# Recommendation tower on one core: first products moved among the last lookups, embeddings of two tiles spread in plain fp32, zeros multiplied at the start

## The diff under test

Products of tile 0's first slots go between the last lookup rounds, and tile 1's first product goes before its other products' waits; x0 loads and scratch data change places in the ring of buffers. Tiles 0 and 1 are copied whole into `emb_full` and spread by one plain fp32 product each instead of two products of halves; they have no `e_low`. Tile 1 is turned and its first slots spread in rounds 14 and 17. Tiles up to 4 have both parts turned and spread within the tile before; only from tile 5 on is the second part split within its own tile. Setup steps move to other rounds. The first table and the first ids are fetched on ScalarE's DMA queue, and TensorE begins with 18 products of a zeroed tile.

```diff
 XRING = 9
 PRODS = 4
-PROD_AT = (0, 3, 1, 2)
+PROD_AT = (3, 0, 1, 2)
...
 HOTS_BEFORE = [sum(CHUNKS_OF[i] for _, i in ROUNDS[:r]) for r in range(NR + 1)]
-CUT_ROUND, W_ROUND, W1_ROUND = 2, 4, 8
-M_ROUND, MC_ROUND, E_ROUND = W_ROUND + 3, W_ROUND + 5, 12
+W_ROUND, W1_ROUND = 5, 5
+M_ROUND, MC_ROUND, E_ROUND = W_ROUND + 3, W_ROUND + 5, 11
 NRAW = 2
 NIDS = 8
 X_ROUND = 9
 NHOT = 16
+WARM = 18
+LATE_TILE = 5
+EXACT_TILES = 2
 PICKS = {2: 0, 3: 1, 4: 2, 5: 3, 7: 4}
 PICKS.update({r: r - 4 for r in range(9, NR)})
-LATE_PICKS = [NR - 4, NR - 3, NR - 2, NR - 1]
-DVE_WEIGHTS, DVE_FIRST_E, SPREAD_ROUND = 14, 16, 15
+DVE_DIAG, DVE_REST, DVE_LOW, DVE_ALPHA, DVE_WEIGHTS = 2, 3, 4, 5, 10
+SPREAD_ROUND, NEXT_E_ROUND, NEXT_SPREAD_ROUND = E_ROUND + 1, 14, 17
...
         id_distances = words(7, n_cut + 2 * P + 3 * 2 * P, HB // 2)[0:NR].bitcast(F16)
         hots_late = words(10, 0, 4 * HB).bitcast(BF16).rearrange("p (i n) -> p i n", n=HB)
-        hots_early = words(3, 0, 4 * HB).bitcast(BF16).rearrange("p (i n) -> p i n", n=HB)
...
         z_lo = sb("z_lo", [P, 2, 2, TB], F32R)
+        warm = z_sb[:].rearrange("p a b n -> p (a b n)")[:, 0:TB]
+        emb_full = z_sb[:, 1]
+        sel_in = const_view("sel", SLOTS + 1, P)
...
         z_ps = [z_banks[:, i] for i in range(2)]
         shared = [bank(f"shared{i}", [P, 2, TB]) for i in range(2)]
         emb_slots = [turned[0][:, 0], turned[0][:, 1], turned[0][:, 2], turned[0][:, 3], turned[1][:, 0]]
-        emb_turned = [turned[1][:, 2], turned[1][:, 1]]
+        emb_turned = [turned[1][:, 2], turned[1][:, 3]]
...
+        first_cols = first_chunk[SMALL[FIRST_SPLIT]] * D
+        def fetch_raw(queue, r):
+            queue.dma_start(ids_b(NIDS - NRAW + r).bitcast(I16), small_ids[r:r + 1].broadcast_to([P, HB])).then_inc(raw_loaded[r], 16)
...
-            first = first_chunk[SMALL[FIRST_SPLIT]] * D
             sp.dma_start(ids_all[:].rearrange("p c s -> p (c s)"), ids).then_inc(ids_here, 16)
-            fetch_raw(0)
             sp.dma_start(const[:, 0:n_early], consts[:, 0:n_early]).then_inc(const_loaded, 16)
-            sp.dma_start(small_in[:, 0:first], small_tables[:, 0:first]).then_inc(table_loaded, 16)
             sp.dma_start(id_rows, small_ids).then_inc(rows_loaded, 16)
-            sp.dma_start(small_in[:, first:], small_tables[:, first:]).then_inc(tables_loaded, 16)
-            fetch_raw(1)
+            sp.dma_start(small_in[:, first_cols:], small_tables[:, first_cols:]).then_inc(tables_loaded, 16)
+            for r in range(1, NRAW):
+                fetch_raw(sp, r)
             sp.wait_ge(rows_folded, 1)
             sp.dma_start(distances, id_distances).then_inc(distances_kept, 16)
...
             sp.dma_start(flat(w2), weights_in[:, 2 * N1:]).then_inc(w2_loaded, 16)
             sp.wait_ge(split, THIRD_STEP)
-            for g in (5, 6):
+            for g in (3, 4):
+                load(g)
+            sp.wait_ge(alpha_turned, 1)
+            for g in (7, 8):
                 load(g)
             sp.wait_ge(hot_ready, HOTS_BEFORE[NR])
             sp.dma_start(dense_raw, dense_in).then_inc(dense_loaded, 16)
             sp.wait_ge(hot_used, HOTS_BEFORE[NR])
-            for g in (3, 4):
+            for g in (5, 6):
                 load(g)
-            sp.wait_ge(alpha_turned, 1)
-            for g in range(7, XS * NT):
+            for g in range(XRING, XS * NT):
                 load(g)
...
-            def cut_alpha():
...
+            def cut_alpha():
                 nc.vector.tensor_tensor(
                     alpha_cut, alpha_rows[:].unsqueeze(3).broadcast_to([P, G, K, D]),
...
             def e_low(t, mc):
-                dve.wait_ge(e_copied, 2 * t + mc + 1)
+                assert t >= EXACT_TILES
+                dve.wait_ge(e_copied, 2 * t + (2 if t < LATE_TILE else mc + 1))
                 nc.vector.tensor_tensor(emb_lo[:, mc], emb_turned[mc], emb_hi[:, mc].bitcast(F32), ALU.subtract).then_inc(e_split, 1)
...
                     dve.wait_ge(e_ready, XS * t + s // 2 + 1)
                 if t == 0 and s == A0:
+                    dve.wait_ge(w1z_split, 1)
+                elif t == 0 and s == B0:
                     dve.wait_ge(hot_ready, HOTS_BEFORE[NR - NR % NIDS])
-                elif t == 0 and s == B0:
-                    dve.wait_ge(w1z_split, 1)
                 elif t == 1 and s == A0:
...
             def tile(t):
-                product(t, A0)
+                if t > 1:
+                    product(t, A0)
                 product(t, A1)
-                if t:
+                if t >= LATE_TILE:
                     e_low(t, 1)
-                    dense_low(t - 1)
-                    z_low(t - 1)
-                else:
-                    keep_upper(LATE_PICKS[0])
+                dense_low(t - 1)
+                z_low(t - 1)
                 product(t, B0)
-                if t == 0:
-                    keep_upper(LATE_PICKS[1])
-                elif t == NT - 1:
+                if t == NT - 1:
                     dense_low(t)
                 product(t, B1)
-                if t == 0:
-                    keep_upper(LATE_PICKS[2])
-                if t < 2:
+                product(t, C0)
+                if t + 1 < NT:
                     e_low(t + 1, 0)
-                product(t, C0)
-                if t == 0:
-                    keep_upper(LATE_PICKS[3])
-                if 2 <= t < NT - 1:
-                    e_low(t + 1, 0)
+                    if t + 1 < LATE_TILE:
+                        e_low(t + 1, 1)
+            nc.vector.memset(warm, 0.0).then_inc(warm_ready, 1)
             find_upper()
             table_rest(0)
             table_low(0)
...
             one_hots(1, 2)
             assert done[0] == SECOND_STEP
             for r in range(2, NR):
-                if r == 3:
-                    table_rest(2)
                 one_hots(r)
                 if r in PICKS:
                     keep_upper(PICKS[r])
-                if r == 3:
+                if r == DVE_DIAG:
+                    cut_w()
+                elif r == DVE_REST:
+                    table_rest(2)
+                elif r == DVE_LOW:
                     table_low(2)
                     assert done[0] == THIRD_STEP
-                if r == CUT_ROUND:
+                elif r == DVE_ALPHA:
                     cut_alpha()
-                if r == DVE_WEIGHTS:
+                elif r == DVE_WEIGHTS:
                     split_weights()
                     w1z_low()
-                if r == DVE_FIRST_E:
-                    e_low(0, 0)
-                    e_low(0, 1)
-            for t in range(NT):
+                elif r == NR - 3:
+                    product(0, A0)
+                elif r == NR - 2:
+                    product(0, A1)
+            product(0, B0)
+            keep_upper(NR - 4)
+            product(0, B1)
+            keep_upper(NR - 3)
+            product(0, C0)
+            keep_upper(NR - 2)
+            product(1, A0)
+            keep_upper(NR - 1)
+            for t in range(1, NT):
                 tile(t)
...
             def copy_e(t, mc):
-                act.wait_ge(e_turned, 2 * t + mc + 1)
+                act.wait_ge(e_turned, 2 * t + (2 if t < LATE_TILE else mc + 1))
                 if t:
                     act.wait_ge(e_ready, XS * t)
-                nc.scalar.activation(emb_hi[:, mc], emb_turned[mc], ACT.Copy).then_inc(e_copied, 1)
+                to = (emb_full if t < EXACT_TILES else emb_hi)[:, mc]
+                nc.scalar.activation(to, emb_turned[mc], ACT.Copy).then_inc(e_copied, 1)
...
                     drain_z(t - 1, (t - 1) % 2, 0)
                     drain_z(t - 1, (t - 1) % 2, 1)
+                if t >= LATE_TILE:
                     copy_e(t, 1)
...
                     mlp_drain("L1 1", t - 1)
                     mlp_drain("L1 3", t - 1)
-                if t + 1 < NT:
+                if 0 < t and t + 1 < NT:
                     copy_e(t + 1, 0)
+                    if t + 1 < LATE_TILE:
+                        copy_e(t + 1, 1)
+            fetch_raw(act, 0)
+            act.dma_start(small_in[:, 0:first_cols], small_tables[:, 0:first_cols]).then_inc(table_loaded, 16)
             table_high(0)
             act.wait_ge(const_loaded, 16)
             cut_ids(0)
...
                 elif r == E_ROUND:
                     copy_e(0, 0)
...
+                elif r == NEXT_E_ROUND:
+                    copy_e(1, 0)
+                    copy_e(1, 1)
                 copy_looked(r, 0)
...
                 if r == W1_ROUND:
                     split_high()
-                if r == W1_ROUND + 3:
+                if r == W1_ROUND + 2:
...
+            def e_taken(t, mc):
+                if t < EXACT_TILES:
+                    pe.wait_ge(e_copied, 2 * t + mc + 1)
+                else:
+                    pe.wait_ge(e_split, 2 * (t - EXACT_TILES) + mc + 1)
             def turn_e(t, mc):
                 k, p = divmod(t, 2)
                 if t:
```

(70 more changed lines are left out.)

## What the kernel has to compute

```python
e = jnp.stack([tbl_0[ids[:, 0]], ..., tbl_15[ids[:, 15]]], axis=1)      # 2048 x 16 x 16
A = jnp.repeat(x0, s, axis=1)                                           # s = 16
Bm = jnp.repeat(xl, f, axis=2).reshape(b, s * f, d)                     # xl = e, f = 39
z = jnp.einsum('bnh,bnd,nk,khd,kd->bkh', A, Bm, alpha, w, hv[..., 0])
h = jnp.concatenate([z.reshape(2048, -1), dense_ctx], axis=1)           # 272 wide
h = jnp.maximum(h @ W_top1 + b_top1, 0.0)                               # 512
h = jnp.maximum(h @ W_top2 + b_top2, 0.0)                               # 256
y = h @ W_top3
```

## Baseline

| | before |
|---|---|
| time, median of 3 runs | 192.49 us (192.15 to 192.94) |
| profiled execution: time / span | 192.47 us / 190.7 us |
| TensorE matmul (PE) busy | 169.6 us, 89%, 1640 instructions |
| VectorE (DVE) busy | 151.0 us, 79%, 189 instructions |
| ScalarE (ACT) busy | 75.5 us, 40% |
| GpSimd (POOL) busy | 116.2 us, 61% |
| DMA | 34.91 MB, mean 183 GB/s |

### One profiled run, no edit

One profiled execution on the slowest core, in us unless ns is written; L12 is line 12 of the kernel. 1 busy time (PEld: TensorE's weight loads), 2 busy tenths in 40 slices (PEclk: granted clock), 3 DMA queues, 4 the chain that ended last, 5 costly groups with the idle time before them and its releaser, 6 DMA issues. The chain is left out here.

```text
span 190.7 us, 4037 instructions
## 1 busy us (share of the span) xinstructions
PE 169.6 (89%) x1640; PEld 116.7 (61%) x1640; DVE 151.0 (79%) x189; ACT 75.5 (40%) x182; POOL 116.2 (61%) x117
## 2 busy tenths in 40 slices
PE   0296999998999782997999999999999999999993
PEld 0043455654666441674886786886886786787791
DVE  0599996687999989928996996996996996996121
ACT  2767164677764533022324323313413413413411
POOL 5888778777887777777777777777787600000000
PEclk9999699999999998599999999999999999999999
DMA  4579999999406499999999997986971000000000
GB/s 111 197 219 338 329 375 323 229 297 232 148 5 139 88 407 327 254 349 198 335 248 245 301 222 208 304 195 216 296 133 35 6 5 0 0 3 0 3 0 2
DMA packets 11261, 34.91 MB, mean 183 GB/s; under 512 B 2951, under 2 KB 4999, under 8 KB 8075
## 3 DMA queue, kind: packets, MB, share of 16 engines
q1 hardware_dynamic: 7622, 33.72, 60.9%
q0 software_dynamic: 3584, 0.92, 4.6%
q10 hardware_dynamic: 36, 0.01, 0.0%
HBM read 34.60 MB, written 0.05 MB: 182 GB/s over the span
## 5 line engine op out<-in xcount | busy, mean ns | idle before, releaser
L406 POOL DMA_INDIRECT emb<-in_tbl,ids_all x112 | 114.8, 1025 | 35.1 <-issue 33.8
L530 DVE TENSOR_TENSOR ring<-ring,turned 128x2048 f32<-128x2048 f32 x40 | 89.5, 2281 | 6.4 <-PE turned L943 6.4
L835 PE MATMUL z_banks<-ring,small_parts 125*96 125x512 bf16 x164 | 44.5, 411 | 10.9 <-DVE ring L453 9.9
L960 PE MATMUL z_banks<-ring,m_all 128*32 128x256 f32 x640 | 41.2, 395 | 1.7 <-DVE ring L530 1.7
L835 PEld LDWEIGHTS z_banks<-ring,small_parts 125*96 125x96 bf16 x164 | 19.6, 130 | 26.2 <-DVE small_parts L438 8.8
L960 PEld LDWEIGHTS z_banks<-ring,m_all 128*32 128x32 f32 x640 | 18.8, 112 | 15.9 <-issue 3.1
L644 ACT ACTIVATE looked_t<-z_banks 96x512 bf16<-96x512 f32 x36 | 21.3, 593 | 16.8 <-PE z_banks L835 16.7
L1001 PE MATMUL shared<-h,w 128*128 128x256 f32 x112 | 27.0, 386 | 0.0
L1001 PEld LDWEIGHTS shared<-h,w 128*128 128x128 f32 x112 | 20.2, 190 | 5.1 <-issue 2.9
L732 ACT ACTIVATE h<-shared,vectors 128x256 f32<-128x256 f32 x28 | 11.8, 471 | 25.1 <-PE shared L991 25.1
L453 DVE TENSOR_SCALAR ring<-ids_more,const 125x1024 bf16<-125x1024 f16 x46 | 19.7, 491 | 2.1 <-PE z_banks L835 1.7
(11 more groups left out here) (84 smaller groups left out, 180.7 us busy)
## 6 DMA issues: line engine op xcount, KB each, us to landing
ring<-in_x SPq DMA_DIRECT2D x24, 1024.0 KB, 15.4
ids_more<-distances SPq DMA_DIRECT2D x8, 256.0 KB, 7.7
ring<-distances SPq DMA_DIRECT2D x8, 256.0 KB, 5.6
emb<-in_tbl,ids_all POOLq DMA_INDIRECT x112
ids_more<-in_dense SPq DMA_DIRECT2D x1, 768.0 KB, 5.6
ring<-in_small SPq DMA_DIRECT2D x1, 576.0 KB, 4.7
ring<-in_small_ids SPq DMA_DIRECT2D x2, 256.0 KB, 4.5
ring<-in_weights SPq DMA_DIRECT2D x1, 512.0 KB, 9.0
```

The source lines that it names most:

```text
L406: pool.indirect_dma_start(emb[:, c, D * s:D * (s + 1)], None, tables[s], bass.IndirectOffsetOnAxis(ids_all[:, c, s:s + 1], 0)).then_inc(ga ...
L530: nc.vector.tensor_tensor(product_of(t, s), x, emb_slots[s].unsqueeze(1).broadcast_to([P, HALF, TB]), ALU.mult).then_inc(prod_ready, 1)
L835: last = mm(z_ps[part][0:2 * PARTS * D, :], small_parts[:, at:at + 2].rearrange("p i j d -> p (i j d)"), hot(n)[:, 512 * part:512 * (part ...
L960: last = mm(z_ps[i][32 * q:32 * (q + 1), 0:TB], m_all[:, s, n], x[:, n], start=s == A0, stop=s == C0, tile_position=(0, 32 * q))
```

## On the chip

Change in run time: -3.3%.

| | before | changed |
|---|---|---|
| median of all executions | 192.32 us (4) | 187.78 us (4; 185.22 to 190.29) |
| ratio | | 0.967 (0.960 to 0.975), that is 186.0 us |
| TensorE matmul busy | 169.6 us | 174.8 us |
| VectorE busy | 151.0 us | 149.3 us |

The change is faster by about 6.3 us.

The account below looks back on a forecast made before the run. The tensor engine was taken to set the pace from 90 us on, so the end moves by what it loses before. 192.5 - 6 (waits, low clock) - 2.5 (first lookups) = 184 us, range 180.5 to 188.5.

Parts of the forecast that it names:

- the first term: Before 90 us on the tensor engine: removing its waits and low clock around tile 1 saves about 6 us.
- the second term: First 15 lookups: warm and with the earlier first table, 2 to 3 us reach the end, entered as 2.5 us.
- About 6 us from the waits and the low clock before 90 us: Tensor engine around tile 1: 3.5 us wait before its spread, 1.5 us low clock, 1.1 us wait before its last slot.
- 2 to 3 us from warm first lookups and the earlier first table: First 15 lookups, 5.83 us before: warm, near half; 2 to 3 us of that, with the earlier table, reach the end.
- Plain fp32 costs nothing (0.25 us a product): Spreading tiles 0 and 1: one plain product takes 0.25 us, a pair of split products 0.40 us, so no cost.
- Two products amid the lookups only use slack: Last lookup rounds: two products cost nothing, as the tensor engine, not the vector engine, is at 9 tenths there.
- Nothing from tile 2 on: From tile 2 to the end: the new order was counted as gaining nothing.
- The strongest other side: Round 5 weight split stalls ScalarE and lookup copies; two products starve last rounds, clock falls: about 194 us; slower given 0.07.

## Looking back

### Why the prediction was right, and what in it was not

The time, 186.0 us by the ratio and 187.78 us in the median, lies in the forecast range of 180.5 to 188.5 us, and the direction was right. Only one of its two terms stood, and that was undersized. That the sum came near is in part luck: 6 + 2.5 = 8.5 us were forecast ahead of tile 2, and the 7.7 us measured there are 8.9 us from the first term less 1.15 us by which tile 0 began later, where the second term had it earlier; 1.4 of the 7.7 us did not reach the end.

**The main cause: TensorE no longer waits, and no longer falls to its low clock, in two places ahead of tile 2.** In the middle it waited for the second part of tile 1's embeddings (3.48 us, then 32 contractions in 3.60 instead of 1.93 us); at 17 to 24 us it ran dry while VectorE did setup, with a granted clock of 0.66 after. Two parts of the change, put into the kernel before one after the other, show it: with tile 1's second part turned and spread within tile 0 the kernel took 0.981 of before (0.975 to 0.987), with VectorE's setup spread over four rounds as well 0.974 (0.970 to 0.977), with the whole change 0.967 (0.960 to 0.975). On the scale of 192.3 us the two parts give 5.1 of the 6.3 us.

| | before | order of tile 1 | order and moved setup | whole change |
|---|---|---|---|---|
| first contraction of tile 0, us | 65.86 | 65.67 | 64.09 | 67.01 |
| first contraction of tile 2, us | 95.04 | 91.52 | 89.89 | 87.31 |
| time by the ratio, us | 192.3 | 188.6 | 187.2 | 186.0 |

- *About 6 us from the waits and the low clock before 90 us.* The mechanism was right, the size was not: from tile 0's first contraction to tile 2's the stretch shrank from 29.2 to 20.3 us, 8.9 us. I had left out a wait of 0.59 us in tile 0, the low clock's cost to the spread itself (2.0 us instead of 1.1), and the turning and spreading that moved in among the lookups. The order of tile 1 alone takes 3.3 us off that stretch, as waits of 0.66 to 1.13 us for products remain there; those went only with the whole change.
- *2 to 3 us from warm first lookups and the earlier first table.* This step failed. Tile 0 began 1.15 us later, not earlier. Warm or cold, the first 15 lookups end at about 14.1 to 14.6 us, and the second round at 16.4 us with the zeros and 16.6 us without: with them TensorE is faster and waits 0.82 us for VectorE's table parts amid the 15. Without the zeros a kernel took 0.964 of before (0.960 to 0.968), the same kernel with them 0.959 (0.952 to 0.967). The first one-hot came at 7.86 us with the table on the second queue and at 7.84 us before. The Trainium skill (TensorE: Matmul & The Clock Gate, Part 1) says that the clock is throttled until activity releases it, so that the first matmuls run slow: the durations agree (a lookup lasts 0.63 us without the zeros, 0.38 to 0.42 us with them), but here the slow ones cost nothing that lasts.
- *Plain fp32 costs nothing (0.25 us a product).* This step failed by a misread count. The profile lists each plain fp32 product as two rows: the 8 rows in 1.99 us that I divided were the four products of one half layer, so a product takes 0.5 us. Spreading tile 0 went from 1.7 to 2.76 us. The Trainium skill (FP8 and Floating Point Precision, TensorE Precision Notes) has true fp32 take four passes: the trace agrees in time, 2.76 / 6 = 0.46 us against 0.12 us from one product of halves to the next. With halves in tiles 0 and 1 and the new order the stretch from tile 0 to tile 2 was 0.7 us shorter than with plain fp32, so leaving the low halves out was not what removed the waits.
- *Two products amid the lookups only use slack.* They cost nothing, as said, but the reason was misread: from 50 to 60 us VectorE was as full before as TensorE (9.96 and 9.98 of 10 us). With them behind the last one-hots the kernel took 185.5 us, not to be told apart from with them ahead, and tile 2 began 0.7 us later, as TensorE then waits 1.6 us for VectorE at the last lookups.
- *Nothing from tile 2 on.* This step failed. TensorE is 7.7 us earlier at tile 2, while the gathers of the large tables start 2.1 us later, as their ids now land at 5.0 instead of 2.9 us. In the profiled execution TensorE waited 2.83 us for tile 4's gathers and went on at a granted clock of 0.50 for 5 us, so tile 4 began 19.9 us after tile 3 instead of 14.5. Turning tile 4's second part later took that wait away and another came at tile 5 (2.49 us); with the first fetches back on SyncE's queue the ids landed at 2.9 us and the wait at tile 4 was 1.67 us. Tile 1, turned early, waits for its gathers too: 1.01 to 3.15 us in four profiled kernels, not at all in the one with the fetches back and in the one with the two products behind the one-hots. Why a gather lands 7.5 to 9.3 us after it is handed over was not tried; the DMA engines are at a share of 0.95 to 1.04 there.
- *The strongest other side* (the weight split in round 5 stalls ScalarE) did not come: both splits run at 26.5 to 28.2 us behind each other, with no wait. Nor did two products starve the last rounds: TensorE waits 0.68 us there, and the granted clock is 1.00.

The parts beyond the two that count (zeros, plain fp32, products amid the lookups, the second queue, the early turns of tiles 2 to 4) bring tile 2 another 2.6 us forward and the time from 187.2 to 186.0 us, which the intervals (0.970 to 0.977 and 0.960 to 0.975) don't separate; by the median of all executions the whole change (187.8 us) is no faster than order and setup alone (187.2 us). They also put the kernel on the gathers' heels: with order and setup alone no wait for gathers shows, and all executions lay within 0.25 us, with the whole change within 5 us. What decides which execution waits for gathers stays open. With tile 4's second part within its own tile and the two products behind the one-hots, four executions lay within 0.4 us and the profiled one has no such wait; whether that is the order or chance was not tried.

### What to carry to other kernels

When one engine sets the pace, list each of its waits ahead of the steady stretch with the low clock that follows it, and ask which instruction of another engine stands in front of the one it waits for: moving VectorE's setup by a few rounds and tile 1's second part into tile 0 gave 5.1 us without doing less work. Before pulling work forward, look at the stream that has its own pace (here the gathers, about 1.25 us each): it becomes the next limit, and its jitter comes into the time. A warm start did not pay here, since the first lookups, once faster, only waited for VectorE.

### What the runs showed of the hardware that was not expected

- A wait of 2.83 us was followed by a granted clock of 0.50 (111 to 116 us, 32 contractions in 3.64 us); in other kernels a wait of 2.49 us was followed by 1.00 and one of 2.16 us by 0.63. So the length of a wait alone does not tell what it costs: here it differed by over 2 us.
- In the first 10 us the granted clock stands at 1.00 in the kernel before, though a single lookup lasts 0.63 us there and 0.38 us at 30 us. Behind the zeros it lasts 0.38 to 0.42 us from the start, so the durations seem to tell the clock there, and the record does not.
- A gather handed over at 103.03 us was in use only at 110.66 us, one handed over at 120.80 us at 130.07 us, while the DMA engines were at a share of 1.03 and 0.95.
- Two fetches on ScalarE's queue beside it made the ids, first on SyncE's queue in both kernels, land at 5.0 us instead of 2.9 us.
